# Softplus from the product's bank with a quadratic for small x, and a new order of the scan stage's opening

## The chip, the cores and the metric

One core of one Trainium2 chip runs the whole program in one launch. The time is what the device takes for one execution, in microseconds (us); lower is better. The core's engines work side by side, each through its own list of instructions in order: TensorE (PE) multiplies matrices into PSUM, VectorE (DVE) and ScalarE (ACT) read and write SBUF and PSUM, GpSimd (POOL) works on SBUF alone, and SyncE (SP) issues the DMAs. They meet only through semaphores.

## The reference, cut to what matters

Input x is 4 batch rows of 512 steps of 128 channels. The program computes x + FFN/2, then x + (two scan layers on the layer norm of x), then x + FFN/2 again. What the change touches is in the scan layer:

```python
xz = einsum("bld,ed->ble", rmsnorm(x) * norm_w, in_w);  xb, z = split(xz)
xb = silu(causal_conv4(xb) + conv_b)                    # 256 inner channels
dbc = einsum("ble,re->blr", xb, x_proj_w)               # 8 rank rows for dt, 16 for B, 16 for C
delta = softplus(einsum("blr,er->ble", dbc[..., :8], dt_w) + dt_b)
dA = exp(delta[..., None] * -exp(a_log))
v_t = 0.6 * v_{t-1} + delta_t * B_t * xb_t;   h_t = dA_t * h_{t-1} + v_t;   y_t = sum_n h_t * C_t
out = ((y + dp * xb) * silu(z)) @ out_w
```

## The kernel before, in words

Three stages follow each other: an FFN of 8 gated experts (class Ffn), the scan layers (class Mamba), and the FFN again. The change is in Mamba alone. It works through 8 pairs i (2 layers x 4 batch rows). A pair has 512 steps in 8 chunks c of 64 steps, and 256 inner channels in 2 halves et of 128 partitions, so 16 units k = 2c + et. Each engine has one hand-written list: a loop over pairs and, in it, over k, in which steps for the next pair (n = i + 1) and the one after are put at fixed k. In pair 0 they come one or two k later (`late`).

For a unit, TensorE makes v with two matmuls (v_product) from the transposed u = delta * xb (transposes, copied to SBUF by ScalarE's scan_inputs) and GpSimd's g = kernel times B (kernel_of); VectorE adds the carry of the chunk before and runs the scan over 16 states x 64 steps (the TENSOR_TENSOR_SCAN); GpSimd computes the carry and multiplies h by C (times_c); the sum over states is done by TensorE (sum_states) for some units and by VectorE (reduce_states) for others. ScalarE makes the decays exp(delta * a), 32 activations of 256 columns for each half sequence (decays); GpSimd takes the first column of each chunk aside (first_decays), on which the first scans wait.

For the next pair there run besides: four convolution taps per half as full products (inner_taps), the silu, the products for dt and C (dt_c_product) and B (b_products), the product dt_product, softplus, u (make_u), and the gate z (gate_product, gate_sigmoid, gate_silu).

Softplus before (softplus, log1p_factors, log1p, make_delta) is relu(x) + log1p(exp(-|x|)), x being the dt product plus dt_b. ScalarE does seven activations per half: relu into delta, |x|, exp, a line and a square (factors of a cubic for small exp), a logarithm, and a mask. VectorE does four: the factors' product, times exp, a copy under the mask into the logarithm, and the sum into delta. All but one of these four have all operands in SBUF.

PSUM has eight banks: two pairs of banks for v (ps_v, 0 to 3), one for transposes and carry, one for y and B, and two called front (6 and 7), through which convolution, dt, gate and norm products of the next pair pass one after the other. So a gate product waits until softplus has read its front bank.

The opening, before pair 0's loop, runs the same steps for pair 0 with nothing beside them, and normalises the last batch row of the layer norm (last_x, last_sq).

## Time and profile before

| | us |
|---|---|
| median of 3 timed runs | 1056.47 |
| lowest and highest of them | 1046.70, 1056.98 |
| the profiled execution, its own time | 1044.76 |
| its span, first to last instruction | 1042.9 |

The profiled execution lies 2 us below the lowest timed run. Its mean granted clock of TensorE is 0.92 of full speed. Over the span TensorE is busy 982.2 us, VectorE 757.0, ScalarE 723.0, GpSimd 660.6. The first FFN ends near 220 us, the scan layers end near 837 us. How to read what follows: times are us from the start of the span; PE is TensorE's matmuls, PEld its weight loads, DVE VectorE, ACT ScalarE, POOL GpSimd; L992 is line 992 of the kernel before; a bracket at a row's end is the idle time of the engine just ahead of it and what ended it. Ends of matmuls are modelled, so a busy PE need not be PE at its peak. A 512-column product is two instructions in the trace. A row of the windows view gives the stretch, its length, the busy time and count of PE, PEld, DVE, ACT and POOL in this order, TensorE's granted clock as a share of full speed, and the DMA's share and rate.

### The profile page before, as it was taken

What the parts mean: (1) busy time and instruction counts of PE and PEld (TensorE: products, weight loads), DVE (VectorE), ACT (ScalarE), POOL (GpSimd) and SP (SyncE); (2) the same over time, 40 slices, a digit from 0 to 9 for tenths busy, and PEclk for the clock granted to TensorE, in tenths of its full rate; (3) what the DMA queues carried; (4) which work ended last, traced back from release to release, by engine and by line L of the source; (5) the groups of instructions that cost most, each with busy time, mean ns of one, the idle gap of its engine ahead of it and who ended that gap; (6) DMA issues with size and microseconds to landing.
All of it is one profiled execution on the core that took longest, in us unless ns stands there. A gap on an engine that the chain in (4) does not pass through costs nothing. (4 is left out here: it accounts for less than half of the span.)

```text
span 1042.9 us, 11520 instructions
## 1 busy us (share of the span) xinstructions
PE 982.2 (94%) x3344; PEld 564.9 (54%) x3344; DVE 757.0 (73%) x1001; ACT 723.0 (69%) x1409; POOL 660.6 (63%) x566
## 2 busy tenths in 40 slices
PE   7999999976899999999999999999989789999998
PEld 3447878742345445454454553544445344588886
DVE  5625556543578999999999999999986956244545
ACT  5458988848766776957868769677450235699996
POOL 0163445511566899898988988989988504444443
PEclk9999999995769989989899899999787889999999
DMA  6220313001111111112112121111124111202030
GB/s 208 82 79 3 107 63 102 1 27 62 40 42 41 61 62 61 63 61 71 51 62 76 53 75 63 61 61 63 61 97 137 49 58 64 81 1 92 2 102 11
DMA packets 28126, 66.63 MB, mean 64 GB/s; under 512 B 4928, under 2 KB 5184, under 8 KB 27936
## 3 DMA queue, kind: packets, MB, share of 16 engines
q1 hardware_dynamic: 28064, 65.90, 18.6%
q8 instruction: 27, 0.44, 0.2%
q14 instruction: 35, 0.29, 0.1%
HBM read 63.39 MB, written 2.49 MB: 63 GB/s over the span
## 5 line engine op out<-in xcount | busy, mean ns | idle before, releaser
L1492 DVE TENSOR_TENSOR_SCAN h<-decay,ps_m 128x1024 f32<-128x1024 f32 x128 | 292.6, 2286 | 23.2 <-PE ps_m L992 15.6
L992 PE MATMUL ps_m<-g,su 80*128 80x512 f32 x512 | 271.3, 656 | 27.8 <-POOL g L1283 12.6
L574 POOL TENSOR_TENSOR hidden_low_f<-hidden_f,hidden_high_f 128x512 fp32r<-128x512 f32 x96 | 124.0, 1292 | 162.0 <-ACT hidden_f L523 162.0
L1181 ACT ACTIVATE decay<-w,aneg 128x256 f32<-128x256 f32 x512 | 212.1, 495 | 11.8 <-DVE w L1397 10.9
L1312 POOL TENSOR_TENSOR hc_for_vector<-h,cb 128x1024 f32<-128x1024 f32 x80 | 191.3, 2391 | 37.7 <-DVE sz L1423 11.4
L992 PEld LDWEIGHTS ps_m<-g,su 80*128 80x128 f32 x512 | 99.9, 207 | 154.2 <-issue 135.9
L1283 POOL TENSOR_TENSOR g<-xn 64x512 f32<-64x512 f32 x128 | 143.9, 1125 | 35.3 <-DVE xn L1451 32.0
L696 DVE TENSOR_TENSOR hidden_low_f<-ps_f,hidden_high_f 128x512 fp32r<-128x512 f32 x96 | 66.4, 692 | 123.0 <-ACT ps_f L520 117.5
L1312 POOL TENSOR_TENSOR hc_for_pe<-h,cb 128x1024 f32<-128x1024 f32 x48 | 115.2, 2401 | 10.4 <-DVE sz L1423 5.4
L1192 ACT ACTIVATE su<-ps_m 64x256 f32<-64x256 f32 x64 | 23.9, 374 | 133.7 <-PE ps_m L975 64.8
L568 POOL TENSOR_TENSOR w_low_f<-w,w_high_f 128x512 fp32r<-128x512 f32 x32 | 39.5, 1298 | 94.5 <-DVE gates_f L661 94.5
L1005 PEld LDWEIGHTS ps_m<-hc_for_pe,ident 128*128 128x128 f32 x512 | 83.8, 199 | 26.3 <-issue 19.2
L1005 PE MATMUL ps_m<-hc_for_pe,ident 128*128 128x128 f32 (+1 forms) x512 | 95.5, 339 | 0.0
L399 PE MATMUL ps_f<-xn_high_f,w_high_f 128*128 128x512 f32 x192 | 82.0, 427 | 0.0
L522 ACT ACTIVATE hidden_high_f<-ps_f,b 128x512 fp32r<-128x512 f32 x96 | 66.4, 692 | 22.2 <-PE ps_f L401 14.5
L515 ACT ACTIVATE hidden_f<-ps_f,b 128x512 f32<-128x512 f32 x64 | 43.7, 687 | 53.3 <-PE ps_f L392 53.3
L419 PE MATMUL ps_f<-hidden_high_f,w_high_f 128*128 128x512 f32 x192 | 75.1, 391 | 0.0
L401 PE MATMUL ps_f<-xn_high_f,w_low_f 128*128 128x512 f32 x192 | 74.8, 390 | 0.0
L400 PE MATMUL ps_f<-xn_low_f,w_high_f 128*128 128x512 f32 x192 | 74.8, 389 | 0.0
L421 PE MATMUL ps_f<-hidden_low_f,w_high_f 128*128 128x512 f32 x192 | 74.8, 389 | 0.0
L420 PE MATMUL ps_f<-hidden_high_f,w_low_f 128*128 128x512 f32 x192 | 74.7, 389 | 0.0
L677 DVE SCALAR_TENSOR_TENSOR prod_f<-ps_f,b,gates_spread_f 128x512 f32<-128x512 f32 x56 | 41.7, 744 | 41.3 <-PE ps_f L417 41.2
(203 smaller groups left out, 1676.9 us busy)
## 6 DMA issues: line engine op xcount, KB each, us to landing
cb<-c_scratch SPq DMA_DIRECT2D x64, 512.0 KB, 3.6
gates_spread_f<-g_scratch SPq DMA_DIRECT2D x64, 256.0 KB, 4.6
...
```

The costliest lines, as they stand in the source:

```text
L399: pe.matmul(out, wh[0][:, s, :], xh[:, c - 1, :], start=True, stop=False)
L400: pe.matmul(out, wh[0][:, s, :], xl[:, c - 1, :], start=False, stop=False)
L401: pe.matmul(out, wl[0][:, s, :], xh[:, c - 1, :], start=False, stop=True).then_inc(s_mm1, 1)
L419: pe.matmul(out, wh[1][:, s, :], hh[:, q % RING, :], start=(f == 0), stop=False)
L421: pe.matmul(out, wh[1][:, s, :], hl[:, q % RING, :], start=False, stop=(f == FT - 1)).then_inc(s_mm2, 1)
L574: pool.tensor_tensor(hl[:, q % RING, :], hf[:, q % RING, :], hh[:, q % RING, :].bitcast(F32), ALU.subtract)\
L992: mm = pe.matmul(ps[:, 2 * et + b, :], su[c % 2][:, et * 128:(et + 1) * 128], g[c % 2][:, b * NS // 2:(b + 1) * NS // 2, :], start=True, s ...
L1005: mm = pe.matmul(ps_y[et][:, PE_FROM[et] * CH:HL], ident[:, :], hcp[et][:, :, n, :], start=(n == 0), stop=(n == NS - 1))
L1181: act.activation(decay[:, half, et, :, n, :], delta[:, et, half * HL:(half + 1) * HL].rearrange("p (c t) -> p c t", t=CH), ACT.Exp, scale= ...
L1283: pool.tensor_tensor(g[c % 2][0:CH, n, :], kern.unsqueeze(1).broadcast_to([CH, NS // 2, CH]), bt[i % 2][:, c, n].unsqueeze(2).broadcast_to ...
L1312: pool.tensor_tensor(out, h[un % HR][:, :, :], cb[:, q % CBR, :, :], ALU.mult).then_inc(s_hc, 1)
L1492: dve.tensor_tensor_scan(h[un % HR][:, :, :].rearrange("p n t -> p (n t)"), decay[:, half, et, ch, :, :].rearrange("p n t -> p (n t)"), ps ...
```

## The change

It does four things.

1. The bias dt_b becomes a ninth row of dt_w, and dtr gets a ninth row of ones (dtr_one), so that the dt product holds x itself.
2. Softplus reads that bank. ScalarE makes t = exp(-|x|) (Abs, Exp), a mask for x < -log 32 and log(1 + t); VectorE makes delta = max(x, 0) + log(1 + t) in one step (softplus_of_large). For small x, ScalarE writes a square of t over the bank (log1p_square), VectorE makes (square + C) * t in the bank (softplus_of_small) and copies it into delta under the mask. Per half: five activations instead of seven, three VectorE steps instead of four, with queue order large(0), small(0), large(1), small(1).
3. The two u products, at one k before, stand at two k now. GpSimd's two waits at k = 7 and 8 for softplus are gone; gate products wait for delta.
4. The opening: pair 0's gate goes ahead of softplus, through the banks of v; its dt and C products through bank 2; pair 1's convolutions go ahead of the first transposes instead of between the first v products; half of the decays, dt, C and norm steps of pair 0 move by one k (`second`, `late`).

```diff
+                            if i == 0 and et:
+                                gate_product(0, 0)
+                            mm = pe.matmul(dt_c_bank(i)[0:32 + NS, :], wi(i, "xp", et * XW, 32 + NS), xb[i % 3][:, et, :],
...
                     def dt_product(i, et):
-                        pe.wait_ge(s_xpc, i * 3 + 2)
+                        if i == 0:
+                            pe.wait_ge(s_init, 7)
+                        pe.wait_ge(s_xpc, i * 3 + (2 if i else 1))
                         if et == 1 and i and i + 1 < PAIRS:
                             pe.wait_ge(s_xr, i + 2)
-                        pe.matmul(front[et], wi(i, "dt_w", et * 128, 128, R), dtr, start=True, stop=True).then_inc(s_dtp, 1)
+                        pe.matmul(front[et], wi(i, "dt_w", et * 128, 128, R + 1), dtr_one, start=True, stop=True).then_inc(s_dtp, 1)
...
                     def gate_product(i, et):
-                        pe.wait_ge(s_sd, (i * ET + et) * 2 + 1)
-                        pe.matmul(front[et], wi(i, "in_z", et * 128, 128), xr[i % 2], start=True, stop=True).then_inc(s_z, 1)
+                        if i:
+                            pe.wait_ge(s_delta, i * ET + et + 1)
+                        pe.matmul(gate_bank(i, et), wi(i, "in_z", et * 128, 128), xr[i % 2], start=True, stop=True).then_inc(s_z, 1)
...
+                        if un == 0:
+                            pe.wait_ge(s_sz, ET)
                         if un == 1:
                             pe.wait_ge(s_a, NB)
+                            pe.wait_ge(s_xpc, 2)
...
                     dt_c_product(0)
+                    gate_product(0, 1)
                     dt_product(0, 0)
                     dt_product(0, 1)
                     pe.wait_ge(s_lnsq, NB)
                     pe.matmul(ps[:, 3, :], ones[:, :], last_sq, start=True, stop=True).then_inc(s_lnvar, 1)
-                    gate_product(0, 0)
                     b_products(0)
-                    gate_product(0, 1)
+                    inner_taps(1, 0, 0, KC)
+                    inner_taps(1, 1, 0, KC)
                     transposes(0, 0)
...
-                            if i == 0 and k < ET:
-                                inner_taps(1, k, 0, KC)
                             late = i == 0
-                            if more and k == 2 + 2 * late:
+                            if more and k == 2 + late:
                                 dt_c_product(n)
-                            if further and k == 3 + 2 * late:
+                            if further and k == 3 + late:
                                 mean_square(i + 2)
...
+                        act.wait_ge(s_at, step(act.activation(t, bank, ACT.Abs)))
+                        act.wait_ge(s_at, step(act.activation(t, t, ACT.Exp, scale=-1.0)))
+                        act.activation(mask, bank, ACT.Relu, scale=-1.0, bias=small_x[:, 0:1])
+                        act.activation(log, t, ACT.Ln, bias=1.0).then_inc(s_lm, 1)
+
+                    def log1p_square(i, et):
+                        t, _, _ = log1p_buffers(i, et)
+                        act.wait_ge(s_pos, i * ET + et + 1)
+                        act.activation(front[et], t, ACT.Square, scale=QUAD_S, bias=sq_bias[:, 0:1]).then_inc(s_fac, 1)
...
                     for et in range(ET):
-                        softplus(0, et)
+                        gate_sigmoid(0, et)
+                    for et in range(ET):
+                        softplus_parts(0, et)
+                    for et in range(ET):
+                        log1p_square(0, et)
                     last_rstd()
-                    for et in range(ET):
-                        gate_sigmoid(0, et)
-                    act.wait_ge(s_a, NB)
                     decays(0, 0, 0, NS)
                     scan_inputs(0, 0)
                     decays(0, 0, NS, ET * NS)
-
-                    second = [3, 9, 7, 7, 6]
+                    act.wait_ge(s_a, NB)
+
                     first = {7: 4, 8: 3, 9: 6, 10: 3, 11: 5, 12: 5, 13: 5, 14: 1}
...
+                            second = [0, 8, 8, 8, 8] if late else [3, 9, 7, 7, 6]
...
-                            if more and k == 2 + 2 * late:
+                            if more and k == 2 + late:
                                 copy_dt_c(n)
-                            if further and k == 3 + 2 * late:
+                            if further and k == 3 + late:
                                 rstd(i + 2)
                             if more and k == 5 + late:
-                                softplus(n, 0)
+                                softplus_parts(n, 0)
                             if more and k == 6 + late:
-                                softplus(n, 1)
+                                log1p_square(n, 0)
+                                softplus_parts(n, 1)
+                            if more and k == 7 + late:
+                                log1p_square(n, 1)
...
-                            if more and k == 7 + (i == 0):
-                                pool.wait_ge(s_r, n * ET + ET)
-                            if more and k == 8 + (i == 0):
-                                pool.wait_ge(s_delta, n * ET + ET)
...
+                        dve.scalar_tensor_tensor(delta[:, et, :], front[et], 0.0, log, ALU.max, ALU.add).then_inc(s_pos, 1)
...
+                        dve.scalar_tensor_tensor(front[et], front[et], QUAD_C, t, ALU.add, ALU.mult).then_inc(s_small, 1)
+                        dve.wait_ge(s_small, i * ET + et + 1)
+                        dve.copy_predicated(delta[:, et, :], mask.bitcast(mybir.dt.uint32), front[et]).then_inc(s_delta, 1)
...
                     for et in range(ET):
-                        log1p_factors(0, et)
-                        log1p(0, et)
-                        make_delta(0, et)
+                        gate_silu(0, et)
+                    copy_b()
                     for et in range(ET):
+                        softplus_of_large(0, et)
+                    for et in range(ET):
+                        softplus_of_small(0, et)
                         make_u(0, et)
-                    copy_b()
                     dve.wait_ge(s_lnrs, NB)
                     dve.tensor_tensor(a[:, 3, :], last_x, ps[:, 3, :], ALU.mult).then_inc(s_a, 1)
-                    for et in range(ET):
-                        gate_silu(0, et)
...
-                            if further and k == 4 + 2 * late:
+                            if further and k == 4 + late:
                                 normed(i + 2)
                             if more and k == 5 + late:
-                                log1p_factors(n, 0)
+                                softplus_of_large(n, 0)
                             if more and k == 6 + late:
-                                log1p(n, 0)
-                                make_delta(n, 0)
+                                softplus_of_small(n, 0)
+                                softplus_of_large(n, 1)
                             if i and k == 5:
                                 residual(i - 1)
                             if more and k == 7 + late:
-                                log1p_factors(n, 1)
-                            if more and k == 8 + late:
-                                log1p(n, 1)
-                                make_delta(n, 1)
-                            if more and k == 9 + late:
-                                make_u(n, 0)
-                                make_u(n, 1)
+                                softplus_of_small(n, 1)
+                            if more and k in (8 + late, 9 + late):
+                                make_u(n, k - 8 - late)
...
+    dt_w[:, R, :] = f["m_dt_b"]
```

**TensorE, the opening**, from the products for dt and C to the first products v. Before (L944 dt_c_product, L962 dt_product, L1036 the variance, L966 gate_product, L954 b_products, L975 transposes, L992 v_product, L983 carry_product, L936 inner_taps):

```order
L944 MATMUL ps_m<-x_res,w 48x512 x2
L962 MATMUL ps_m<-w 128x512 x2
L1036 MATMUL ps_m<-decay,ones 128x512
L966 MATMUL ps_m<-xn,w 128x512
L954 MATMUL ps_m<-w,x_res 64x16 x16
L966 MATMUL ps_m<-xn,w 128x512
L975 MATMUL ps_m<-ident,w 64x128 x2
L992 MATMUL ps_m<-g,su 128x512 x2
L975 MATMUL ps_m<-ident,w 64x128 x2
L983 MATMUL ps_m<-su,g 16x256
L936 MATMUL ps_m<-w 128x512 x4
L992 MATMUL ps_m<-g,su 128x512 x2
```

And with the change (L957, L977, L1056, L982, L967, L947, L991, L1011 in the order of the same functions):

```order
L957 MATMUL ps_m<-x_res,w 48x512
L982 MATMUL ps_m<-xn,w 128x512
L957 MATMUL ps_m<-x_res,w 48x512
L982 MATMUL ps_m<-xn,w 128x512
L977 MATMUL ps_m<-w 128x512 x2
L1056 MATMUL ps_m<-decay,ones 128x512
L967 MATMUL ps_m<-w,x_res 64x16 x16
L947 MATMUL ps_m<-w 128x512 x8
L991 MATMUL ps_m<-ident,w 64x128 x2
L1011 MATMUL ps_m<-g,su 128x512 x2
```

The gate products have moved ahead of dt_product, one of them between the two halves of dt_c_product; the eight taps of pair 1 have moved from between the first products v to a place ahead of the first transposes.

**ScalarE, pair 0**, from the first decays behind the inner sigmoids of pair 1 to the rstd for pair 2. Before (L1181 decays, L1112 squares, L1192 and L1194 scan_inputs, L1141 and L1144 copy_dt_c, L1116 rstd):

```order
L1181 ACTIVATE decay<-w,aneg 128x4x64 x3
L1112 ACTIVATE w<-a 128x512
L1181 ACTIVATE decay<-w,aneg 128x4x64 x9
L1192 ACTIVATE su<-ps_m 64x256
L1194 ACTIVATE su<-ps_m 16x256
L1181 ACTIVATE decay<-w,aneg 128x4x64 x14
L1192 ACTIVATE su<-ps_m 64x256
L1194 ACTIVATE su<-ps_m 16x256
L1181 ACTIVATE decay<-w,aneg 128x4x64 x6
L1141 ACTIVATE w<-ps_m 8x512
L1144 ACTIVATE w<-ps_m 16x512
L1116 ACTIVATE ps_m<-ps_m,eps_m 128x512
```

With the change (L1130 squares, L1196 decays, L1207 and L1209, L1157 and L1160 copy_dt_c, L1134 rstd):

```order
L1130 ACTIVATE w<-a 128x512
L1196 ACTIVATE decay<-w,aneg 128x4x64 x8
L1207 ACTIVATE su<-ps_m 64x256
L1209 ACTIVATE su<-ps_m 16x256
L1196 ACTIVATE decay<-w,aneg 128x4x64 x16
L1157 ACTIVATE w<-ps_m 8x512
L1160 ACTIVATE w<-ps_m 16x512
L1207 ACTIVATE su<-ps_m 64x256
L1209 ACTIVATE su<-ps_m 16x256
L1196 ACTIVATE decay<-w,aneg 128x4x64 x8
L1134 ACTIVATE ps_m<-ps_m,eps_m 128x512
L1135 ACTIVATE ps_m<-ps_m 128x512
```

The decays of pair 0's second half come in groups of eight behind each scan-input copy, and the copies for dt and C and the rstd stand one k earlier among them.

**VectorE, scans 5 to 8 of a steady pair** (pair 1, the next pair's softplus). Before (L1406 reduce_states, L1383 log1p_factors, L1427 residual, L1539 the carry, L1492 the scan, L1390 and L1392 log1p, L1397 make_delta):

```order
L1406 TENSOR_REDUCE u<-hc_for_vector 128x64
L1383 SCALAR_TENSOR_TENSOR w<-xn,w 128x512
L1427 TENSOR_TENSOR a<-a,ps_m 128x512
L1539 TENSOR_TENSOR ps_m<-ps_m,carry_in 128x16
L1492 SCALAR_TENSOR_TENSOR h<-decay,ps_m 128x1024
L1390 TENSOR_TENSOR w<-w,ps_m 128x512
L1392 COPY_PREDICATED w<-xn,w 128x512
L1397 TENSOR_TENSOR w<-w 128x512
L1539 TENSOR_TENSOR ps_m<-ps_m,carry_in 128x16
L1492 SCALAR_TENSOR_TENSOR h<-decay,ps_m 128x1024
L1383 SCALAR_TENSOR_TENSOR sz<-sz 128x512
L1539 TENSOR_TENSOR ps_m<-ps_m,carry_in 128x16
```

With the change (L1402 softplus_of_large, L1407 and L1409 softplus_of_small):

```order
L1418 TENSOR_REDUCE u<-hc_for_vector 128x64
L1402 SCALAR_TENSOR_TENSOR w<-ps_m,w 128x512
L1439 TENSOR_TENSOR a<-a,ps_m 128x512
L1547 TENSOR_TENSOR ps_m<-ps_m,carry_in 128x16
L1504 SCALAR_TENSOR_TENSOR h<-decay,ps_m 128x1024
L1407 SCALAR_TENSOR_TENSOR ps_m<-ps_m,w 128x512
L1409 COPY_PREDICATED w<-xn,ps_m 128x512
L1402 SCALAR_TENSOR_TENSOR w<-ps_m,sz 128x512
L1547 TENSOR_TENSOR ps_m<-ps_m,carry_in 128x16
L1504 SCALAR_TENSOR_TENSOR h<-decay,ps_m 128x1024
L1407 SCALAR_TENSOR_TENSOR ps_m<-ps_m,sz 128x512
L1409 COPY_PREDICATED w<-w,ps_m 128x512
```

Between scans 6 and 7 stand three operations as before, but all of them read PSUM; behind scan 7 one operation has become two, and the three behind scan 8 are gone.

## Rows read from the trace of the kernel before

**Rows 1.** Windows by stage: us, busy us (count) by engine, clock, DMA, GB/s.

```profile
261.20:346.99 85.79, 79.17 (x213) 36.09 (x212) 63.18 (x55) 54.98 (x123) 58.39 (x55) 0.82 0.13 44
...
483.75:552.08 68.33, 67.27 (x225) 34.00 (x226) 66.10 (x65) 50.43 (x113) 62.08 (x55) 0.93 0.19 63
...
687.82:756.00 68.18, 63.65 (x209) 30.57 (x209) 66.97 (x63) 47.52 (x108) 63.51 (x55) 0.87 0.18 63
```

**Rows 2.** Finer windows: the opening, pair 0's middle, and two parts of a steady pair.

```profile
233.60:257.30 23.70, 13.81 (x44) 6.46 (x44) 8.97 (x14) 19.83 (x40) 4.57 (x6) 0.50 0.18 69
...
294.60:330.90 36.30, 34.14 (x113) 18.84 (x111) 29.95 (x27) 24.08 (x52) 23.52 (x21) 0.76 0.12 44
...
504.00:534.40 30.40, 30.36 (x110) 17.36 (x111) 29.84 (x28) 22.45 (x48) 29.29 (x25) 0.83 0.21 70
536.60:568.90 32.30, 32.30 (x103) 14.95 (x102) 31.83 (x31) 24.59 (x56) 28.20 (x27) 1.00 0.18 65
```

**Rows 3.** Timeline of TensorE, a steady pair: start, us, line, tiles, [idle before].

```profile
504.04 1.95 PE L992 MATMUL ps_m<-g,su 80*128 80x512 f32 x4 [1.06 <-POOL g L1283]
...
512.99 3.78 PE L992 MATMUL ps_m<-g,su 80*128 80x512 f32 x4
...
534.40 1.88 PE L992 MATMUL ps_m<-g,su 80*128 80x512 f32 x4
```

**Rows 4.** Timeline of GpSimd and of VectorE, the same pair.

```profile
500.55 2.38 POOL L1312 TENSOR_TENSOR hc_for_vector<-h,cb 128x1024 f32<-128x1024 f32 x1 [1.62 <-DVE sz L1423]
...
536.39 0.18 DVE L1539 TENSOR_TENSOR ps_m<-ps_m,carry_in 128x16 f32<-128x16 f32 x1 [1.14 <-PE ps_m L992]
```

**Rows 5.** VectorE by line: count, shortest/median/longest ns, starts, shapes.

```profile
L1383 DVE SCALAR_TENSOR_TENSOR w<-xn,w x8: 683/688/1519, 238.8 to 710.4; 128x512 f32<-128x512 f32 x8
...
L1390 DVE TENSOR_TENSOR w<-w,ps_m x8: 661/664/689, 239.9 to 714.6; 128x512 f32<-128x512 f32 x8
...
L1392 DVE COPY_PREDICATED w<-xn,w x8: 731/1506/2770, 240.6 to 715.3; 128x512 f32<-128x512 uint32 x8
...
L1397 DVE TENSOR_TENSOR w<-w x12: 691/692/2682, 241.4 to 716.8; 128x512 f32<-128x512 f32 x12
...
L1370 DVE SCALAR_TENSOR_TENSOR x_res<-ps_m,w x6: 725/742/751, 230.3 to 691.1; 128x512 f32<-128x512 f32 x6
```

**Rows 6.** Timeline of the opening.

```profile
230.16 0.61 ACT L1217 ACTIVATE decay<-decay 128x512 f32<-128x512 f32 x1
...
232.19 0.68 DVE L1446 COPY w<-ps_m 8x512 f32<-8x512 f32 x1 [1.15 <-PE ps_m L944]
...
250.12 6.47 ACT L1181 ACTIVATE decay<-w,aneg 128x256 f32<-128x256 f32 x16
...
257.31 6.49 ACT L1181 ACTIVATE decay<-w,aneg 128x256 f32<-128x256 f32 x16
...
262.44 4.54 PE L936 MATMUL ps_m<-w 128*128 128x512 f32 x8
...
268.80 2.29 DVE L1492 TENSOR_TENSOR_SCAN h<-decay,ps_m 128x1024 f32<-128x1024 f32 x1 [5.29 <-PE ps_m L992]
```

**Rows 7.** Timeline of pair 0: ScalarE's steps, and scans 6 and 12.

```profile
263.70 0.37 ACT L1192 ACTIVATE su<-ps_m 64x256 f32<-64x256 f32 x1
...
267.01 0.69 ACT L1123 ACTIVATE xn<-ps_m,neg_conv_b 128x512 f32<-128x512 f32 x1 [2.56 <-PE ps_m L936]
...
275.28 0.62 ACT L1112 ACTIVATE w<-a 128x512 f32<-128x512 f32 x1
...
288.95 0.57 ACT L1141 ACTIVATE w<-ps_m 8x512 f32<-8x512 f32 x1
...
291.37 0.66 ACT L1116 ACTIVATE ps_m<-ps_m,eps_m 128x512 f32<-128x512 f32 x1 [1.24 <-PE ps_m L928]
...
294.62 2.29 DVE L1492 TENSOR_TENSOR_SCAN h<-decay,ps_m 128x1024 f32<-128x1024 f32 x1
...
330.86 2.29 DVE L1492 TENSOR_TENSOR_SCAN h<-decay,ps_m 128x1024 f32<-128x1024 f32 x1
```

110 lines of the change are left out of this document (49 added, 61 removed).

## The prediction, made blind

> **What bounds the kernel now.** I read the page of the profile first, then the windows by stage. The scan stage works through eight pairs (a layer and a batch row), each with sixteen scans, k = 0 to 15. The first pair takes 85.79 us from its first scan to the next pair's first scan, a later one 68.33 us [rows 1]: pair 0 is 17.5 us longer than its work needs.
>
> Then I cut a steady pair at its products (finer windows). From the product for scan 6 to that for scan 12, TensorE is busy 30.36 of 30.40 us at a granted clock of 0.83; from scan 12 to the next pair's fourth it is busy 32.30 of 32.30 us at 1.00 [rows 2]. VectorE is nearly as full, 29.84 and 31.83 us, so its share alone does not tell which of the two sets the pace. The timeline does. TensorE waits once in that pair, 1.06 us for GpSimd's g; and a product that takes 1.88 us at the upper level (2.4 GHz) took 3.78 us at 512.99, at the lower one (1.2 GHz) [rows 3]. VectorE waits 1.14 us for a product at 536.39, and the wait of TensorE for g goes back to GpSimd, which stood 1.62 us for VectorE's gated output [rows 4]. A steady pair is therefore a ring: TensorE sets the pace from scan 6 to scan 12, VectorE and TensorE together from there to the gated outputs of scans 2 and 3, then GpSimd once. The softplus steps on VectorE (between scans 5 and 10) lie beside the part where TensorE is late.
>
> The stage's opening is different: VectorE idles 5.29 us before scan 1 for a product, and the chain runs through ScalarE's decays and TensorE's convolutions [rows 6]. TensorE's clock was at 0.50 from 233.6 to 257.3 us [rows 2].
>
> **The change, part by part.** *Softplus in a steady pair.* VectorE drops four operations per half: at their medians 0.69 + 0.66 + 1.51 + 0.69 = 3.55 us, at their shortest 2.76 us [rows 5]. It gets two steps with one PSUM operand; the nearest row is the 0.74 us of a step of the same kind [rows 5]. The copy under a mask now reads its data from PSUM, which no row shows: 0.73 us at the least, 1.51 us if it is stretched as its median is today [rows 5]. I take 0.73, since the one removed operation that read PSUM never left 0.66 to 0.69 us [rows 5]. New cost 2.21 (up to 2.99) us, so a pair saves 1.1 to 2.7 us on VectorE. ScalarE loses four steps of about 0.65 us a pair, and gets waits on VectorE (the square waits for the step for large x). Behind those waits stand the second half's steps, the decays and the copy of B; all of them had room, as ScalarE is busy 50.43 of 68.33 us [rows 1]. On the path: VectorE ahead of scan 12 waits for TensorE's product instead, so I book 0 for pairs 1 to 5; the ends are 0 and the whole wait of TensorE, 1.06 us in each of five pairs, 5.3 us. If TensorE were not late there, the saving would count in full (rival A).
>
> *Pair 6* has no convolutions for a later pair. TensorE is busy 63.65 of 68.18 us, VectorE 66.97 [rows 1]: here VectorE is late. I take 1 us (TensorE is soon late again), ends 0 and 2.7.
>
> *The opening, to scan 1.* Up to the first copy of the rank rows, ending at 232.9 us, only the gate products are new, and they stand in gaps of TensorE. ScalarE ends the squares at 230.8 [rows 6], then two gate sigmoids of three steps (2.0 us each, from steps of at most 0.69 [rows 7]), then two halves of four steps, about 2.45 us each: 239.7. VectorE's step for large x ends at 240.0 and 240.7 (behind the copy of B, which ends near 239.3), ScalarE's squares of 0.68 follow, VectorE's small step and masked copy (0.74 + 0.73) give delta at 242.4 and, with a u product of 0.7 between, 245.2; the second u ends at 245.9.
> The first sixteen decays take 6.47 us from 242.4 [rows 6] and end at 248.9. TensorE meanwhile runs the two convolutions of pair 1, now ahead of the first transposes. Such a convolution (eight instructions) took 4.54 us at 262.44 while the clock rose [rows 6]; four products cost 3.5 us at the upper level and 6.9 at the lower. I take 6.0 and 3.5: the transposes come at 251.9 (249.3 with both at the upper level, 256.2 with both at the lower). Transposes 0.4 and two scan-input copies 0.75 [rows 7] lead to 253.1; the second sixteen decays, 6.49 us [rows 6], end at 259.6; GpSimd's first-decay step, about 0.5, lets scan 1 start at 260.2 instead of 268.80 [rows 6]. Before, both convolutions stood between the first products, which made scan 1 wait 5.29 us.
>
> Here a rule speaks against the new order. The rows show it first: from 233.6 to 257.3 us TensorE was busy 13.81 of 23.70 us and had the lower level throughout [rows 2], and the convolution at 262.44, soon after, still took 4.54 us [rows 6]. The Trainium skill (TensorE: Matmul & The Clock Gate, What's actually happening) says that the array's clock is throttled unless recent activity releases it. By that rule taken strictly, both convolutions, which follow an idle TensorE, start low; with both wholly low the opening gains 4.3 us less and the sum below would be 14.2 instead of 18.5.
>
> *From scan 1 to scan 6* ScalarE's queue decides, whatever the clock: a pair of copies 0.75, two sigmoids 4.0, squares 0.55, 32 decays at 6.49 / 16 = 0.405 us, 13.0, two more pairs of copies 1.5, two copies for dt and C 1.2, and the rstd of two steps 1.3 (its first is 0.66) [rows 6, 7]: 22.3 us, from 259.6 to 281.95. VectorE's normalisation (a step of 0.74 [rows 5]) and a carry step (0.18 [rows 4]) stand behind that rstd and ahead of scan 6, so scan 6 is at 282.9 instead of 294.62 [rows 7]: 11.7 us gained, with the two ends of the convolutions 7.4 and 14.3.
>
> *From scan 6 to scan 12* the kernel took 36.24 us [rows 7], with TensorE busy 34.14 of 36.30 at 0.76 [rows 2]. The work is the list that a steady pair runs in 30.40 us at 0.83 (30.36 x 0.83 = 25.2 and 34.14 x 0.76 = 25.9 us of upper-level time). VectorE's late masked copies and joint u products, which held TensorE, are shorter or apart. I take the steady pair's 30.4: 5.8 us gained; ends 2.2 (old clock, only the idle time goes) and 10.4 (all at the upper level, 25.9). From scan 12 to the pair's end nothing changes.
>
> **Sum.** 11.7 + 5.8 + 1 + 0 = 18.5 us; ends 7.4 + 2.2 = 9.6, and 14.3 + 10.4 + 2.7 + 5.3 = 32.7. The profiled execution took 1044.76 us, span 1042.9: the sum gives 1026.3 (1012 to 1035). But that execution is below all three timed runs (1046.7, 1056.47, 1056.98); from the median the same sum gives 1038.0. One program differs by 10 us from run to run, so I forecast midway, 1032 us, and the range goes from the lower base less 32.7 to the median less 9.6: 1012 to 1047.
>
> **Rivals.** *A: VectorE really paces every pair.* For it: VectorE busy 66.10 of 68.33 us [rows 1]. Against it: the 1.14 us wait [rows 4] and TensorE without a gap [rows 2]. Then six pairs give 2.7 each besides the 17.5 of the opening: 33.7 less than the midway base of 1050.5, about 1017 us. Chance 0.10.
> *B: the opening gives its gain back.* The convolutions run low and the list from scan 6 keeps its old clock, so that only the smallest ends and less remain (0 to 9.6): 1041 to 1050, about 1046 us. For it: the clock of 0.50 and 0.76 in these stretches [rows 2]. Against it: ScalarE's queue is free of the clock. Chance 0.13.
> *C: slower, by the clock of TensorE.* In pairs 1 to 6 the stretch from scan 6 to 12 has (1 - 0.83) x 2 x 30.4 = 10.3 us at the lower level [rows 2], and each further microsecond there costs 0.5. If the moved waits before the gate and dt products open gaps in which the clock falls longer, the steady pairs grow. To be 1% slower it must eat 18.5 + 10.6 us, 4.85 a pair, or 9.7 us more at the lower level in each; with 10.3 more, twice today's, 6 x 5.15 = 30.9 us are lost and the time is 1050.5 - 18.5 + 30.9 = 1063. For it: the 10 us between runs. Against it: the order of TensorE in a steady pair stays, and its new waits end earlier than the old. Chance 0.05.
> *D: the masked copy from PSUM is stretched like the old one.* Then VectorE saves only 1.1 a pair; as that lies beside TensorE, the time stays at 1032, and at most pair 6 loses its 1 us. It is part of the forecast.
>
> **How the numbers follow.** Forecast with D 0.72, A 0.10, B 0.13, C 0.05. A measurement here can tell about 1%, 10.6 us, from no change. Of the forecast's 0.72 some 0.04 fall within 1%, should the runs lie as the slow ones did; of B's 0.13, 0.03 pass it. Faster 0.04 less than 0.72, plus 0.10 and 0.03: 0.81; within 1% 0.14; slower 0.05. The range leaves out C, parts of A and the upper edge of B.
>
> **What would show it.** Right: scan 1 near 260, scan 6 near 283, scan 12 near 313, pair 1 starting 17 us earlier; later pairs still near 68 us with TensorE busy for 66 of it and VectorE waiting 1 to 3 us more for products; steps on PSUM flat at 0.74. Wrong: steady pairs under 66.5 us (A), convolutions over 12 us or scan 6 after 288 (B), a clock under 0.75 from scan 6 to 12 in the later pairs (C), masked copies near 1.5 us (D).

## The result, and the profile after

The changed kernel took 1024.05 us (median of four executions, 1023.09 to 1043.41), the kernel before, run beside it, 1053.97 us (1046.70 to 1056.98): ratio 0.9723, 95% interval 0.9655 to 0.9791, faster. The profiled execution took 1023.86 us, span 1022.0; against the 1042.9 of before that is 20.9 us less. Executions of one kernel differ by up to 2.8% with the mean granted clock (the changed kernel's four: 0.933 to 0.935, and 0.915 in the one of 1043.41 us), so the ratios leave out those over 1.5% above a kernel's fastest, and the profiles of old_loop, vector_less, around_out and around_out_gate, which are of such executions, serve for pairs at a like clock alone.

The windows by stage, cut where each pair's first scan starts (pairs 0 to 7), answer to [rows 1]:

```profile
257.51:332.16 74.65, 70.47 (x197) 31.93 (x196) 56.58 (x53) 54.57 (x123) 56.75 (x55) 0.84 0.15 50
332.16:396.02 63.86, 62.86 (x228) 31.90 (x229) 61.98 (x62) 48.84 (x109) 59.45 (x55) 1.00 0.19 67
396.02:462.79 66.77, 65.44 (x223) 32.13 (x223) 62.59 (x62) 48.25 (x109) 59.17 (x55) 0.95 0.18 64
462.79:531.41 68.62, 67.48 (x225) 33.56 (x226) 62.46 (x63) 48.59 (x109) 59.41 (x55) 0.93 0.19 62
531.41:598.34 66.93, 65.79 (x225) 32.47 (x226) 62.78 (x63) 48.60 (x109) 59.38 (x55) 0.95 0.18 64
598.34:661.98 63.64, 62.51 (x225) 31.54 (x226) 61.99 (x62) 48.49 (x109) 59.35 (x55) 1.00 0.20 67
661.98:734.66 72.68, 66.61 (x204) 31.89 (x204) 60.31 (x61) 45.03 (x102) 59.04 (x55) 0.81 0.16 59
734.66:800.26 65.60, 60.68 (x183) 30.55 (x182) 52.67 (x52) 22.00 (x52) 53.26 (x47) 0.84 0.33 113
```

Three rows of the kernel before, the same cuts (pairs 1, 5 and 6; pairs 2 to 4 read like pair 1):

```profile
346.99:415.40 68.41, 67.52 (x227) 33.96 (x228) 66.49 (x64) 50.63 (x113) 61.06 (x55) 0.93 0.18 62
...
620.38:687.82 67.44, 65.79 (x225) 32.48 (x226) 65.91 (x64) 50.41 (x112) 62.06 (x55) 0.95 0.18 64
687.82:754.18 66.36, 61.83 (x204) 29.84 (x204) 65.15 (x63) 47.09 (x106) 61.72 (x53) 0.88 0.18 64
```

The reader is to see three things. Pair 1 starts 14.83 us sooner (332.16, was 346.99). Pairs 1 to 5 together take 329.82 us in place of 340.83, 11.0 less, but unevenly: 63.64 to 63.86 us at a granted clock of 1.00, 66.8 to 66.9 at 0.95, 68.62 at 0.93. Pair 6 takes 6.3 us more, at 0.81. What follows pair 7's first scan is 1.4 us shorter. VectorE is busy 3.6 us less in a pair (62.46 in pair 3, was 66.10 [rows 1]).

The timeline of the changed kernel: the opening (the first eight rows, answering to [rows 6, 7]), then TensorE behind the b products of pair 1 (the next two) and of pair 3 (the next four), and in pair 6 (the last two).

```profile
230.92 1.13 PE L982 MATMUL ps_m<-xn,w 128*128 128x512 f32 x2 [1.04 <-DVE x_res L1386]
...
241.26 0.28 DVE L1463 COPY xn<-ps_m 64x128 f32<-64x128 f32 x1 [4.49 <-PE ps_m L967]
...
244.50 9.81 PE L947 MATMUL ps_m<-w 128*128 128x512 f32 x16 [3.28 <-DVE w L1409]
...
254.56 0.38 ACT L1207 ACTIVATE su<-ps_m 64x256 f32<-64x256 f32 x1 [3.50 <-PE ps_m L991]
...
255.39 6.49 ACT L1196 ACTIVATE decay<-w,aneg 128x256 f32<-128x256 f32 x16
...
262.52 2.29 DVE L1504 TENSOR_TENSOR_SCAN h<-decay,ps_m 128x1024 f32<-128x1024 f32 x1 [2.73 <-POOL decay L1312]
...
283.13 0.58 ACT L1135 ACTIVATE ps_m<-ps_m 128x512 f32<-128x512 f32 x1
...
284.62 2.29 DVE L1504 TENSOR_TENSOR_SCAN h<-decay,ps_m 128x1024 f32<-128x1024 f32 x1
...
357.89 2.04 PE L967 MATMUL ps_m<-w,xb 128*64 128x16 f32 x32
360.04 1.96 PE L1011 MATMUL ps_m<-g,su 80*128 80x512 f32 x4
...
488.69 2.04 PE L967 MATMUL ps_m<-w,x_res 128*64 128x16 f32 x32
490.82 2.31 PE L1011 MATMUL ps_m<-g,su 80*128 80x512 f32 x4
...
494.45 2.08 PE L982 MATMUL ps_m<-xn,w 128*128 128x512 f32 x2
496.32 3.62 PE L1011 MATMUL ps_m<-g,su 80*128 80x512 f32 x4
...
682.24 2.58 PE L1011 MATMUL ps_m<-g,su 80*128 80x512 f32 x4 [1.52 <-POOL g L1303]
...
691.85 3.60 PE L967 MATMUL ps_m<-w,x_res 128*64 128x16 f32 x32
```

Scan 6 is at 284.62 (was 294.62) and scan 12 at 315.65 (was 330.86 [rows 7]). In pair 1 the four products behind the b products take 1.96 us, the upper level (2.4 GHz); in pair 3, after the same b products at the same 2.04 us, the next four take 2.31 us, and four products at 496.32 take 3.62 us, the lower level (1.2 GHz). In pair 6 the b products themselves, 3.60 us, run at the lower level. The waits of VectorE, of pair 1 and of pair 3 (line, releaser: us, times, longest), show what that does:

```profile
DVE ps_m L1547 <- PE ps_m L1011: 1.0, 2, 0.8
...
DVE ps_m L1547 <- PE ps_m L1011: 5.5, 5, 3.2
```

VectorE's new steps, three of their groups (count, busy us, mean ns), beside [rows 5]. None is stretched: all sixteen of each kind took 0.67 to 0.74 us.

```profile
L1409 DVE COPY_PREDICATED w<-xn,ps_m 128x512 f32<-128x512 uint32 x8 | 5.8, 726 | 0.3
...
L1402 DVE SCALAR_TENSOR_TENSOR w<-ps_m,w 128x512 f32<-128x512 f32 x8 | 5.5, 682 | 0.0
...
L1407 DVE SCALAR_TENSOR_TENSOR ps_m<-ps_m,sz 128x512 f32<-128x512 f32 x8 | 5.4, 678 | 0.0
```

### The profile page after: what moved, and what is told of

The parts are those of the page before. It is cut to its first block and busy times, and to the rows that moved or that the text cites. A ratio compares the mean times of both kernels' runs of the same rounds, so it can differ in the third digit from the quotient of the medians.

```text
span 1022.0 us, 11442 instructions
## 1 busy us (share of the span) xinstructions
PE 970.5 (95%) x3344; PEld 557.3 (55%) x3344; DVE 726.2 (71%) x986; ACT 707.6 (69%) x1377; POOL 643.9 (63%) x566
## 5 line engine op out<-in xcount | busy, mean ns | idle before, releaser
L1011 PE MATMUL ps_m<-g,su 80*128 80x512 f32 x512 | 269.0, 651 | 20.1 <-POOL g L1303 11.0
L1196 ACT ACTIVATE decay<-w,aneg 128x256 f32<-128x256 f32 x512 | 212.0, 495 | 1.5 <-DVE w L1409 0.7
L1011 PEld LDWEIGHTS ps_m<-g,su 80*128 80x128 f32 x512 | 97.8, 203 | 145.7 <-issue 133.9
L1303 POOL TENSOR_TENSOR g<-xn 64x512 f32<-64x512 f32 x128 | 136.0, 1063 | 27.6 <-DVE xn L1463 26.0
L1332 POOL TENSOR_TENSOR hc_for_pe<-h,cb 128x1024 f32<-128x1024 f32 x48 | 113.1, 2355 | 10.1 <-DVE sz L1435 5.5
L1207 ACT ACTIVATE su<-ps_m 64x256 f32<-64x256 f32 x64 | 23.9, 374 | 136.3 <-PE ps_m L999 61.7
```

Of the source, the lines that this page charges most:

```text
L1011: mm = pe.matmul(ps[:, 2 * et + b, :], su[c % 2][:, et * 128:(et + 1) * 128], g[c % 2][:, b * NS // 2:(b + 1) * NS // 2, :], start=True, s ...
L1196: act.activation(decay[:, half, et, :, n, :], delta[:, et, half * HL:(half + 1) * HL].rearrange("p (c t) -> p c t", t=CH), ACT.Exp, scale= ...
L1303: pool.tensor_tensor(g[c % 2][0:CH, n, :], kern.unsqueeze(1).broadcast_to([CH, NS // 2, CH]), bt[i % 2][:, c, n].unsqueeze(2).broadcast_to ...
L1332: pool.tensor_tensor(out, h[un % HR][:, :, :], cb[:, q % CBR, :, :], ALU.mult).then_inc(s_hc, 1)
```

## Experiments

Unless a table says otherwise, a pair is measured from its first scan to the next pair's. Edits are to the changed kernel. Each run was timed beside the kernel before on its chip (before: medians 1058.50, 1051.88 and 1053.06 us in the three groups of four).

**again: the same kernel once more.**

> The changed kernel, unaltered, for a second profile of its pairs. In its first profile pairs 1 to 6 took 63.9, 66.8, 68.6, 66.9, 63.6 and 72.7 us at a granted clock of 1.00, 0.95, 0.93, 0.95, 1.00 and 0.81. Theory 1 (TensorE paces the steady pairs and the lower level of its clock comes by chance): pairs of 63.6 to 68.6 us again but not the same ones short, length and clock going together, total 1023 to 1028 us. Rival (the length of a pair is set by its own instructions): pairs 1 and 5 at 63.6 to 63.9 and pair 6 at 72.7 us again.

Measured: 1026.08 us. Its windows, pairs 1, 5 and 6:

```profile
334.53:398.39 63.86, 62.87 (x228) 31.89 (x229) 61.98 (x62) 48.81 (x109) 59.44 (x55) 1.00 0.19 67
...
600.67:664.29 63.62, 62.51 (x225) 31.54 (x226) 61.95 (x62) 48.46 (x109) 59.29 (x55) 1.00 0.20 67
664.29:736.99 72.70, 66.71 (x204) 31.90 (x204) 60.34 (x61) 45.00 (x102) 59.08 (x55) 0.81 0.17 59
```

All of the scan stage starts 2.38 us later (the feed-forward part ahead of it differs), yet pairs 0 to 6 are as long as in the first profile, to 0.02 us, at the same clock. So the place of the falls is not drawn anew in each execution, and the rival's mark came. But the execution of 1043.41 us, at a mean clock of 0.915, was of this kernel too and has no profile, so the instructions alone do not fix the place either.

**vector_pad: VectorE's work back.** In `softplus_of_large`, for pairs 1 to 7:

```diff
+for extra in range(3 if i else 0):
+    dve.scalar_tensor_tensor(delta[:, et, :], front[et], 0.0, log, ALU.max, ALU.add).then_inc(s_pad, 1)
+    dve.wait_ge(s_pad, ((i - 1) * ET + et) * 3 + extra + 1)
```

> The changed kernel with VectorE's step for large x issued four times instead of once in each half of pairs 1 to 7, so that VectorE gets back 6 steps of 0.68 us, 4.1 us a pair, about what the change took from it. Theory 1 (TensorE paces the steady pairs, VectorE waits for its products): the steps fill VectorE's waits, pairs at most as long as the longest of before (68.6 us), total 1024 to 1032 us. Rival A (VectorE paces): 7 x 4.1 = 28 us more, about 1052 us. Theory 2 (both bind in turn: less work on VectorE is what lets TensorE keep its upper level): pairs 1 to 5 back at 67.4 to 68.5 us with the lower level behind the b products in each, about 11 us more, 1035 us.

Measured: 1046.01 us (1043.81 to 1049.14), ratio 0.9865 (0.9799 to 0.9931). Pairs 1 to 6: 72.36, 68.13, 68.11, 72.24, 71.40, 70.55 us. Windows of pairs 2 and 4, and TensorE's wait in pair 1 (pairs 2 and 4 have the same):

```profile
409.74:477.87 68.13, 65.83 (x225) 32.42 (x226) 65.61 (x69) 48.47 (x109) 59.38 (x55) 0.95 0.19 63
...
545.98:618.22 72.24, 70.36 (x225) 35.56 (x226) 65.54 (x68) 48.46 (x108) 59.33 (x55) 0.88 0.18 59
```

```profile
PE ps_m L968 <- DVE a L1443: 0.8, 1, 0.8
```

About 22 us, between Theory 2 and rival A; Theory 1's 1024 to 1032 falls. But the steps don't simply add: at the clock of 0.95 a pair is 1.2 to 1.4 us longer than the changed kernel's 66.8, not 4.1. The rest is clock: pairs 1, 4 and 5 stand at 0.88 to 0.90. The added steps also make the residual late, and TensorE waits 0.8 us for it ahead of its b products, a wait that the changed kernel hasn't.

**old_loop: the new opening with the old softplus in pairs 1 to 7.** (The old functions put back with their semaphores; the bias stays in the product.)

```diff
-softplus_parts(n, 0)
+old_softplus(n, 0)
...
-log1p_square(n, 0)
-softplus_parts(n, 1)
-log1p_square(n, 1)
+old_softplus(n, 1)
...
+pool.wait_ge(s_r, i * ET + ET)
...
+pool.wait_ge(s_delta, n * ET + ET)
```

> The new opening and the bias in the product, but for pairs 1 to 7 the softplus of before: its five steps of ScalarE to a half with mask, line and square, its four steps of VectorE, both u products at one place, and GpSimd's two waits. Theory 1 (the steady pairs gain nothing by the softplus, what they gained is the clock's chance): the total of the changed kernel, 1022 to 1030 us. Theory 2 (both bind in turn): the opening's 15 us stay, the 11 us of pairs 1 to 5 go, and pair 6 gets 6 us back: 1029 to 1036 us. Rival A (VectorE paces): 1022 plus the 4 us a pair that VectorE gets back, 1048 to 1052 us.

Measured: 1042.41 us (1033.40 to 1049.40), ratio 0.9810 (0.9733 to 0.9887). Between Theory 2 and rival A again. Beside it on the same chip stand 1058.50 for the kernel before and 1026.08 for the changed one (one execution), so each half looks worth about 16 us, clock included; with old_loop's four from 1033.40 to 1049.40 us that split is rough. The pairs say more. Windows of pairs 1 and 3:

```profile
341.19:407.40 66.21, 64.72 (x231) 32.61 (x232) 65.52 (x65) 50.68 (x114) 61.80 (x55) 0.97 0.18 64
...
482.33:549.75 67.42, 65.79 (x225) 32.47 (x226) 65.88 (x65) 50.07 (x113) 62.05 (x55) 0.95 0.18 64
```

With the old softplus a pair takes 67.42 us at 0.95, 0.5 to 0.7 more than the changed kernel's, and 68.34 at 0.93, no more than its 68.62. At 0.97 it takes 66.21 us with VectorE busy 65.52, and the view of waits lists none of VectorE's in that pair: there VectorE sets the length. The opening's gain stays: from the product of the ones behind pair 0's convolutions to pair 1's first scan it takes 105.9 us here, 104.3 in the changed kernel and 118.9 in the kernel before.

**out_twice: TensorE's gap filled.**

```diff
-for et in range(ET):
+for et in [0, 1, 0, 1] if i < PAIRS - 1 else range(ET):
     pe.wait_ge(s_yg, i * ET + ET)
     mm = pe.matmul(bank_y, wo(i, "out_w", et * D, D), ...
```

> The changed kernel with the output product of pairs 0 to 6 made twice over (4 products of 128x512 in place of 2, the second two writing the same sums again), which fills TensorE's wait of 0.9 to 1.5 us for GpSimd's kernel behind it. Theory C (that gap and the 16-column b products behind it are what let the clock fall to the lower level): the pairs of 66.8 to 72.7 us fall to 64 to 65 us, total 1010 to 1017 us. Rival (the fall has nothing to do with the gap): up to 1 us more in each pair, total 1022 to 1031 us, and the lower level behind the b products as before.

Measured: 1019.03 us (1014.41 to 1035.37), ratio 0.9603 (0.9537 to 0.9669). Pairs 1 to 5: 64.31, 66.88, 68.74, 67.24, 63.95. Windows of pairs 3 and 6:

```profile
462.80:531.54 68.74, 68.74 (x229) 34.82 (x230) 61.44 (x62) 48.44 (x108) 59.24 (x55) 0.93 0.18 62
...
662.73:729.18 66.45, 62.61 (x208) 30.10 (x208) 60.99 (x61) 44.88 (x102) 59.13 (x55) 0.89 0.18 64
```

Of Theory C's pairs only pair 6 fell (72.68 to 66.45 us), where the gap had been longest (1.52 us, the level falling right behind it). That the filled gap did it is not shown: in convs_back and convs_around, below, the same wait (1.53 and 1.52 us) stands unfilled, the level does not fall behind it (the b products there take 2.04 us), and the pair takes 68.1 us at 0.87. In pairs 1 to 5 the rival holds: TensorE now has no gap at all, each is 0.1 to 0.5 us longer, and in pairs 2 to 4 the lower level is there as before (0.95, 0.93, 0.95).

**vector_less: VectorE's work reduced further.**

```diff
+w = 16 if i else L
-dve.scalar_tensor_tensor(front[et], front[et], QUAD_C, t, ALU.add, ALU.mult).then_inc(s_small, 1)
+dve.scalar_tensor_tensor(front[et][:, 0:w], front[et][:, 0:w], QUAD_C, t[:, 0:w], ALU.add, ALU.mult).then_inc(s_small, 1)
...
```

> The changed kernel with the branch for small x left out of 496 of the 512 columns in pairs 1 to 7 (the quadratic's product and the masked copy run on 16 columns), which takes four steps of about 0.7 us, some 2.2 us a pair, from VectorE and changes the result there. Theory 2 (VectorE paces a pair while TensorE's clock is at its upper level, TensorE where it is not): the 1.00 pairs, 1 and 5, fall from 63.7 to TensorE's 62.5 to 63 us, and where TensorE waits less for VectorE the lower level may go from pairs 2 to 4 as well: 1008 to 1020 us. Theory 1 (TensorE paces in any case): 1021 to 1025 us. Rival A (VectorE alone paces): 7 x 2.2 = 15 us less, 1008 us, with the lower level still there.

Measured: median 1046.99 us, four executions from 1024.25 to 1049.34. The shortest had a mean clock of 0.935, the other three 0.910 to 0.913; the profile is of one of those three. No theory had this: with 2 to 3 us less of VectorE in a pair, not one of its pairs 1 to 6 is shorter than 67.8 us. Windows of pairs 1 and 3:

```profile
333.81:402.39 68.58, 67.68 (x228) 34.12 (x229) 59.89 (x63) 48.93 (x109) 59.41 (x55) 0.93 0.17 62
...
470.51:542.22 71.71, 70.66 (x225) 35.71 (x226) 59.73 (x63) 48.57 (x109) 59.33 (x55) 0.88 0.17 60
```

At 0.93 the pair takes 68.58 us with VectorE busy 59.89; the kernel before took 68.33 with 66.10 [rows 1]. There TensorE paces (VectorE waits 7.7 us for its products), and rival A falls. That less work on VectorE brought the lower level is not shown: the shortest execution, of the same program, takes the changed kernel's time, and that kernel once took 1043.41 us.

**gate_twice: TensorE's work increased.** In `gate_product`:

```diff
-pe.matmul(gate_bank(i, et), wi(i, "in_z", et * 128, 128), xr[i % 2], start=True, stop=True).then_inc(s_z, 1)
+for again in range(2 if i else 1):
+    mm = pe.matmul(gate_bank(i, et), wi(i, "in_z", et * 128, 128), xr[i % 2], start=True, stop=True)
+mm.then_inc(s_z, 1)
```

> The changed kernel with the two gate products of pairs 1 to 7 made twice over, 2.2 us a pair more of TensorE at the upper level, and 3.2 to 4 us where the first falls into the lower one, with no wait of TensorE's there that would hide it. Theory 1 (TensorE paces): +2.2 us in pairs 1 and 5, +3.2 to 4 in pairs 2 to 4 and 6, some 17 us in all, 1041 us. Theory 2 (VectorE paces at the upper level, TensorE at the lower): +0 to 1 us in pairs 1 and 5, +3.2 to 4 in pairs 2 to 4 and 6, 13 to 17 us in all, 1036 to 1041 us. Rival A (VectorE alone paces): 0 to 3 us.

Measured: 1031.72 us (1030.98 to 1032.31), ratio 0.9803 (0.9755 to 0.9852). Pairs 1 to 6: 68.86, 65.18, 65.36, 65.37, 70.06, 68.11. Windows of pairs 3 and 5:

```profile
473.53:538.89 65.36, 64.23 (x229) 32.31 (x230) 62.25 (x62) 48.46 (x109) 59.34 (x55) 1.00 0.18 66
...
604.26:674.32 70.06, 69.00 (x229) 34.68 (x230) 61.69 (x63) 48.56 (x109) 59.47 (x55) 0.93 0.17 61
```

At 1.00 the changed kernel has pairs 1 and 5 alone, but convs_around, below, has pairs 2 and 4 (pair 4 shown, then VectorE's wait in pair 3 of gate_twice):

```profile
526.55:590.20 63.65, 62.51 (x225) 31.53 (x226) 62.08 (x62) 48.48 (x109) 59.38 (x55) 1.00 0.19 67
```

```profile
DVE ps_m L1549 <- PE ps_m L1013: 2.4, 3, 1.1
```

The same pair at the same clock grows by 1.7 us (63.45 to 65.18 in pair 2, 63.65 to 65.37 in pair 4), and by the same 1.7 us TensorE is busier. VectorE, busy as long as before, waits 2.4 us for products where it waited 1.0. So at the upper level too TensorE sets the pair in the changed kernel, against Theory 2's 0 to 1 us; at lower clocks pairs grow by 1.4 to 2.1 us (68.86 from 66.8 to 66.9 at 0.95, 70.06 from 68.62 at 0.93). But pairs 2 to 4, which had fallen, now keep the upper level, and 1 and 5 have lost it: pairs 1 to 6 together take 402.9 us, in the changed kernel 402.5. The total is longer because the scan stage starts later (the product of the ones at 235.12 us, in the changed kernel at 227.87), which the edit does not touch.

**b_split: the b products in two runs.**

```diff
-if more and k == 7 + late:
-    b_products(n)
+if more and k in (7 + late, 8 + late):
+    b_products(n, *((0, NC // 2) if k == 7 + late else (NC // 2, NC)))
...
-if more and k == 7 + late:
+if more and k == 8 + late:
     copy_b(n)
```

> The changed kernel with the 32 b products of 16 columns issued 16 and 16, in two steps with the products of a scan between, and the copy of b one step later. Theory C, narrowed after the output product made twice left pairs 2 to 4 as they were (the run of 32 products of 16 columns is what the lower level follows): pairs 2 to 4 fall from 66.8 to 68.6 to 64 to 65 us, 8 to 10 us in all, 1013 to 1016 us. Rival (the fall follows from something else): the same pairs within 1 us, total 1021 to 1026 us.

Measured: 1063.92 us (1061.34 to 1065.82), ratio 1.0108 (1.0055 to 1.0160); neither. Pairs 1 to 5 all stand at 0.88 to 0.90, 71.2 to 72.2 us, and all four executions have a mean clock of 0.903 to 0.908:

```profile
485.38:556.81 71.43, 69.30 (x225) 34.61 (x226) 62.20 (x62) 48.56 (x109) 59.36 (x55) 0.90 0.18 60
```

**convs_back: pair 1's convolutions at their old place.**

```diff
-inner_taps(1, 0, 0, KC)
-inner_taps(1, 1, 0, KC)
 transposes(0, 0)
...
+if i == 0 and k < ET:
+    inner_taps(1, k, 0, KC)
```

> The changed kernel with the convolutions of pair 1 put back where the kernel before had them, between the first v products of pair 0, and no longer ahead of the first transposes. The prediction's term for the opening has them early: scan 1 would come about 3 us sooner without them (ScalarE's wait of 3.5 us for the transposes goes), but scan 2 and 3 then wait for 9.8 us of convolutions on TensorE at the upper level and up to twice that at the lower: scan 6 at 287 to 293 us in place of 284.6, total +2 to +8 us. Rival (the convolutions early are a loss, the rest of the new order gives the 15 us): scan 6 at 281 to 283 us, total -2 to -4 us.

Measured: 1034.95 us (1023.88 to 1052.26), ratio 0.9773 (0.9683 to 0.9864). The stage began at another time here, so I count from the product of the ones (227.87 in the changed kernel, 233.07 here). Scan 1 comes 34.6 us after it, no sooner than in the changed kernel (34.65), scan 6 58.1 (56.75), 1.3 us later, which neither forecast had, and pair 1 108.7 (104.29; 118.9 in the kernel before). The early convolutions give 4.4 of the opening's 14.6 us, and 3.1 of these behind scan 6: from there to scan 12 it takes 34.10 us in place of 31.03. Profile against profile the span is 12.9 us longer: 5.2 from the later start, 4.4 from the opening, 2.1 behind pair 7's first scan, and only 1.2 from pairs 1 to 6 (pairs 3 to 5 at 0.93 take 5.8 us more, pair 6 at 0.87 takes 4.6 less).

**convs_around: the first transposes between the two convolutions.**

```diff
 inner_taps(1, 0, 0, KC)
-inner_taps(1, 1, 0, KC)
 transposes(0, 0)
+inner_taps(1, 1, 0, KC)
```

> The changed kernel with the first transposes of pair 0 between the two convolutions of pair 1, and no longer behind both. The prediction's step for the opening (ScalarE's queue sets scan 6): ScalarE waits 3.5 us for these transposes in the changed kernel, so scan 1 and scan 6 come 3 to 3.5 us sooner, scan 6 at 23.7 in place of 27.1 us after scan 0 or scan 0 earlier by as much, and pair 1 starts 101 us behind the product of the ones (104.3 in the changed kernel). Rival (TensorE sets scan 6, its 9.8 us of convolutions come first either way): scan 1 sooner, pair 1 within 1 us of 104.3 us. The later pairs keep the changed kernel's lengths only as far as the clock does, so the total, about 1020 us by the first, can't tell the two apart.

Measured: 1018.35 us (1016.30 to 1030.05), ratio 0.9692 (0.9603 to 0.9780). Scan 6 comes 52.0 us after the product of the ones, 4.7 us sooner, more than the 3.5 expected; pair 1 after 102.6, only 1.7 sooner. The windows from scan 6 to 12 say where the rest went, this kernel and then the changed one:

```profile
281.70:315.79 34.09, 34.09 (x109) 18.39 (x110) 22.78 (x23) 20.89 (x44) 20.85 (x20) 0.72 0.13 47
```

```profile
284.62:315.65 31.03, 30.16 (x107) 17.30 (x106) 22.56 (x24) 19.81 (x42) 21.93 (x21) 0.78 0.15 51
```

ScalarE's queue did set scan 6 in the changed kernel: with its wait for the transposes gone, scan 6 comes sooner although the convolutions take 9.5 us. From there TensorE is full without a gap, at 0.72, and takes 3.1 us back.

**around_out and around_out_gate: the additions put together.**

> The last kernel with the output product of pairs 0 to 6 made twice as well, as a version that may beat both. If the two gains add up (3.3 us at the opening, 5 to 8 us in pairs 6 and 7, where the product made twice alone gave a total of 1014 to 1020 us): 1011 to 1017 us. If the earlier pair 1 moves the lower level of the clock into other pairs: 1015 to 1035 us.

Measured: 1025.64 us (1021.72 to 1039.29), ratio 0.9712 (0.9644 to 0.9780). The two gains don't add up. In the profile, which is of the longest execution, pairs 1 to 5 stand at 0.88 to 0.95, as the second forecast had it; what the shorter ones did is not recorded.

> The last kernel with the first gate product of pairs 1 to 7 made twice as well, 1.1 us a pair more of TensorE at the upper level right behind the b products, where the lower level followed in most pairs. If more work there keeps the upper level (as in pairs 2 to 4 with both gate products made twice): pairs 1 to 6 at 65 to 66 us, granted clock 1.00, 1008 to 1014 us. If the level falls in some pairs all the same: those at 68 to 70 us, total 1018 to 1030 us.

Measured: median 1031.10 us, 1014.69 to 1032.34. TensorE is busy all of pairs 1 to 5 (68.09 of 68.09 us in three of them) and the clock is 0.93 to 0.95 nevertheless. Filling TensorE's time was not enough here, though the shortest execution of the same program reached a mean clock of 0.953 (0.940 in the profiled one). Of all versions out_twice and convs_around did best, some 5 us under the changed kernel; their intervals overlap its own.

**before_gate_twice: the same addition to the kernel before.**

> The kernel before with both gate products of pairs 1 to 7 made twice, as was done to the changed kernel. Theory 1 (TensorE's work at its granted clock sets a steady pair: length times clock is 63.5 us without and 65.3 us with the products twice, whatever VectorE does): pairs at 65.5 us where the clock is 1.00, 68.7 at 0.95. Theory 2 (VectorE's 66.1 us set a floor in the kernel before, which the change lowers to 62): no pair under 67 us, those at 1.00 at 67 to 67.5 us, and at 0.95 68.7 us. In both the opening stays as it was, total 1040 to 1060 us.

Measured: 1062.12 us (1051.06 to 1066.45), ratio 1.0050 (1.0009 to 1.0092). Windows of pairs 1 to 3, and a wait of TensorE's in pair 1:

```profile
350.73:418.16 67.43, 64.72 (x231) 32.45 (x232) 66.44 (x65) 50.51 (x113) 61.06 (x55) 1.00 0.18 63
418.16:487.30 69.14, 67.25 (x228) 33.05 (x228) 66.06 (x64) 50.17 (x113) 62.12 (x55) 0.95 0.18 62
487.30:553.67 66.37, 64.72 (x231) 32.50 (x232) 65.68 (x65) 50.57 (x113) 61.76 (x53) 1.00 0.18 65
```

```profile
PE ps_m L994 <- DVE h L1494: 1.3, 1, 1.3
```

At 1.00 its pairs take 67.43 and 66.37 us, where the changed kernel with the same TensorE work takes 65.2 to 65.4. Theory 1's 65.5 falls, and Theory 2 is right on the floor, if 0.6 us too high for one pair: at the upper level VectorE's 66 us were the bound. In pair 1 TensorE waits for VectorE's scan, and in neither pair does VectorE wait for a product. At 0.95 the two kernels differ by 0.3 to 0.6 us (69.14 and 69.47 against 68.86).

**Read together.** Pairs of like clock side by side (us; in brackets VectorE busy):

| clock | before | new opening, old softplus (old_loop) | changed | more VectorE (vector_pad) | less VectorE (vector_less) |
|---|---|---|---|---|---|
| 0.88 | | | | 72.24 (65.54) | 71.71 (59.73) |
| 0.93 | 68.33 (66.10) | 68.34 (66.05) | 68.62 (62.46) | | 68.58 (59.89) |
| 0.95 | 67.44 (65.91) | 67.42 (65.88) | 66.93 (62.78) | 68.13 (65.61) | |
| 0.97 | | 66.21 (65.52) | | | |
| 1.00 | | | 63.64 (61.99) | | |
| 1.00, gate twice | 67.43 (66.44), 66.37 (65.68) | | 65.36 (62.25) | | |

The changed kernel's length times its clock is nearly one number: 63.6 x 1.00, 66.9 x 0.95 and 68.6 x 0.93 give 63.6 to 63.8 us. That is TensorE's work at the upper level, and it sets the changed kernel's pairs at every clock seen here. With the old softplus it does so up to about 0.95; above, VectorE's busy time and up to a microsecond more is the floor, 66.2 to 67.4 us. Where the new softplus has its floor is not shown: no pair here reached it.

## Why the prediction was right, and where it was not

The direction, the time (1032 forecast, range 1012 to 1047) and half of its ground, the opening, came out. The sum is nearer than its terms, and that is luck: profile against profile 20.9 us came where 18.5 were forecast, because an unforecast gain of 11.0 in pairs 1 to 5 and an unforecast loss of 6.3 in pair 6 nearly cancel. By the medians run side by side it is 29.9 us.

*Opening, forecast 11.7 + 5.8 = 17.5 us, measured 14.8.* The chain was the one described. Delta came at 244.35 (242.4 forecast), the convolutions took 9.81 us (9.5), the transposes came at 254.15 (251.9), ScalarE's queue took 21.9 us, from 261.8 to 283.7 (22.3), scan 6 came at 284.62 (282.9), and the part to scan 12 took 31.03 us (30.4). The error up to scan 6 is the 2 us ahead of delta, which all later rows carry. I had the first gate product "in gaps of TensorE"; it is queued behind the wait for the second half of xb, so it starts at 230.92 and its sigmoid at 232.09, not at 230.8, and ScalarE's steps end at 240.83, not 239.7. VectorE's steps for large x stand behind the copy of B, which ends at 241.54, not 239.3; ScalarE waits 1.35 us for them. That the convolutions would meet the lower level showed in part: the clock was 0.50 from 244.5 to 249.5 us and 1.00 from 250.5 on, and they took 9.81 us, where the same sixteen products of pair 0 took 7.11. This agrees with the rule cited from the Trainium skill (TensorE: Matmul & The Clock Gate, What's actually happening). How the opening's gain splits among its edits is known for the convolutions alone (4.4 us, convs_back).

*Pairs 1 to 5, forecast 0 (0 to 5.3 us), measured 11.0.* This step failed. Its first half stands: at the clock that the kernel before had, VectorE's saving is worth nothing (68.62 us against 68.33 at 0.93; 68.58 even with 2.6 us less). The step assumed without saying so that the clock would stay as it was, 0.93 in pairs 1 to 4 and 0.95 in pair 5. It is 0.93 in one pair of five now, 0.95 in two and 1.00 in two. What the saving does is lower the floor that shows then: VectorE's 66 us don't fit into a pair of 63.64. As an estimate from the table, 2.4 us in each of the two pairs at 1.00 and some 0.5 us in each of the two at 0.95, about 6 of the 11 us, need the saving; the other 5 the kernel before could have had at that clock. Whether the change also brought the higher clock is not shown. The sign I had set for rival A, pairs under 66.5 us, appeared twice, without A being true.

The saving itself was also mis-sized, 1.1 to 2.7 us a pair where 3.6 came off. I priced the removed steps by their medians, 3.55 us a half. By the means over all sixteen halves they took 3.94, with a long tail (a masked copy up to 2.77 us [rows 5]), and the new ones 2.08 in place of 2.21: 3.7 us a pair.

*Pair 6, forecast 1 us less, measured 6.3 more.* The prediction's row for it ends at 756.00, 1.8 us behind pair 7's first scan at 754.18; the pair took 66.36 us. Its premise stands: the view of waits lists no wait of VectorE's for TensorE there before. What failed is the term's "TensorE is soon late again", priced without the clock. Rival C's mechanism appeared in this one pair: TensorE waited 1.52 us for g behind the output product, the level fell there and stayed down over the b products (0.81 for the pair, 0.88 before), and VectorE now waits 10.1 us for products. With the wait filled the pair took 6.2 us less, but some 4.6 of these came in convs_back and convs_around too, where the wait stands unfilled and the level does not fall behind it. Why it fell there in the changed kernel stays open.

*Rivals.* D did not come: the masked copies stayed at 0.72 to 0.74 us. B did not come. Rival A, VectorE alone, falls at 0.93, and Theory 1, TensorE in any case, at 1.00 with the old softplus. What is left of Theory 2 holds for the old softplus, where the clock decides which engine binds; with the new one TensorE bound every pair from 1 to 5 that I could compare.

*Open.* What decides in which pairs the level falls. The changed kernel repeated its pairs to 0.02 us in two executions, and a third took 1043.41 us, so one profile of an edited kernel does not tell what the edit did to the falls. In the profiles they stand elsewhere after nearly every edit. With more VectorE work (vector_pad, 0.917 to 0.921) and with the split b products (0.903 to 0.908) the mean clock is lower in all four executions than in three of the changed kernel's four (0.933 to 0.935). Neither TensorE's one gap nor the run of b products alone explains the falls. Totals also carry up to 7.5 us from ahead of the scan stage: the product of the ones lies between 227.87 and 235.33 us in the profiles.
